# Moving y's copy to ScalarE, halving the last placement and reordering carries, queue and head of a selective-scan kernel

**Profile.** How to read it: one execution, slowest core, us unless ns; L and a number is a source line. 1 busy time by engine, 2 the same in 40 slices (tenths; PEclk the granted TensorE clock), 3 DMA queues, 4 the chain that set the end, 5 groups by cost and what they waited for, 6 DMA issues and landing times.

```text
span 790.8 us, 16970 instructions; the slowest of 8 cores (786.5 to 790.8 us)
## 1 busy us (share of the span) xinstructions
PE 662.9 (84%) x6560; PEld 346.0 (44%) x6560; DVE 697.4 (88%) x587; ACT 657.2 (83%) x990; POOL 541.2 (68%) x334
## 2 busy tenths in 40 slices
PE   2267989898899989899898988989898989899895
PEld 2222444444444545344453544444444444444363
DVE  6449999989999998989899899999989999999991
ACT  3258989798989989798998989898898989798933
POOL 7619578795959789594968969595966959521310
PEclk9996999999999999999999999999999999999996
DMA  3332121222222222222221222221222122221000
GB/s 85 79 90 77 44 59 56 62 66 57 75 53 70 62 54 67 51 80 47 71 61 55 64 58 73 52 75 50 62 67 57 58 56 72 50 68 37 24 15 14
DMA packets 72145, 46.94 MB, mean 59 GB/s; under 512 B 56057, under 2 KB 62650, under 8 KB 71994
## 3 DMA queue, kind: packets, MB, share of 16 engines
q1 hardware_dynamic: 72066, 45.87, 21.1%
HBM read 34.11 MB, written 11.73 MB: 58 GB/s over the span
## 4 chain that ended last, share of the span: by engine, by line
POOL 45%; issue 18%; PE 15%; ACT 9%; DVE 6%; SPq 4%; DMA 3%; ACTq 0%; POOLq 0%; DVEq 0%
PE y_ps L642 6%; DVE state L969 5%; POOL sp_c L352 4%; POOL sp_c L363 4%; POOL sp_t L366 4%; POOL sp_c L361 4%; POOL rstd L1144 3%; POOL delta_parts_sb L380 3%; POOL sp_c L354 3%; POOL dx_parts_sb L388 3%; POOL x L1170 3%; POOL sp_t L375 3%; POOL root_diag L1148 3%; ACT decay L784 3%; PE input_ps L603 3%
## 5 line engine op out<-in xcount | busy, mean ns | idle before, releaser
L969 DVE TENSOR_TENSOR_SCAN state<-decay,state 128x1040 f32<-128x1040 f32 x256 | 612.7, 2426 | 30.8 <-POOL state L1111 17.0
L771 ACT ACTIVATE state<-input_ps 128x1024 f32<-128x1024 f32 x248 | 276.9, 1117 | 60.6 <-PE input_ps L603 57.1
L642 PE MATMUL y_ps<-state,c_cols 128*32 128x128 f32 x3968 | 281.2, 411 | 31.0 <-DVE y_tok L985 27.8
L784 ACT ACTIVATE decay<-exponent_ps 128x1024 f32<-128x1024 f32 x252 | 261.9, 1039 | 7.3 <-PE exponent_ps L584 6.4
L584 PE MATMUL exponent_ps<-delta_rows,a_rows 128*128 128x256 bf16 x1008 | 158.8, 282 | 41.7 <-ACT decay L784 28.8
L642 PEld LDWEIGHTS y_ps<-state,c_cols 128*32 128x32 f32 x3968 | 124.9, 120 | 117.2 <-issue 86.1
L603 PE MATMUL input_ps<-dx_rows,b_rows 128*128 128x512 bf16 x504 | 160.3, 401 | 0.3 <-ACT state L771 0.2
L584 PEld LDWEIGHTS exponent_ps<-delta_rows,a_rows 128*128 128x128 bf16 x1008 | 89.3, 101 | 117.4 <-ACT decay L784 84.7
L1111 POOL COPY state<-state 128x64 f32<-128x64 f32 x56 | 19.9, 372 | 135.5 <-DVE state L969 135.5
L603 PEld LDWEIGHTS input_ps<-dx_rows,b_rows 128*128 128x128 bf16 x504 | 29.3, 98 | 110.3 <-issue 84.6
L899 ACT ACTIVATE hidden<-post_ps,hidden_bias,per_row_sb 128x128 f32<-128x128 f32 x120 | 50.1, 494 | 1.3 <-PE post_ps L739 0.9
(11 more groups left out here) (131 smaller groups left out, 641.1 us busy)
## 6 DMA issues: line engine op xcount, KB each, us to landing
b_rows<-b_parts SPq DMA_DIRECT2D x128, 72.0 KB
dx_rows<-dx_parts SPq DMA_DIRECT2D x128, 72.0 KB
delta_rows<-delta_parts SPq DMA_DIRECT2D x256, 36.0 KB
b_parts<-b_parts_sb SPq DMA_DIRECT2D x64, 48.0 KB, 1.9
dx_parts<-dx_parts_sb SPq DMA_DIRECT2D x64, 48.0 KB, 2.0
delta_parts<-delta_parts_sb SPq DMA_DIRECT2D x32, 96.0 KB, 2.2
x_in<-in_x SPq DMA_DIRECT2D x16, 128.0 KB, 2.3
x_res<-in_x SPq DMA_DIRECT2D x16, 128.0 KB, 2.2
```

The costliest lines, as they stand in the source:

```text
L642: last = mm(y_ps[32 * g:32 * g + 32, 0:P], c_cols[:, kp, t, :], state[:, kp, :, 1 + G * (2 * s + n) + g], start=(s == 0 and n == 0), stop= ...
L771: act.activation(state[:, (k + 1) % 2, :, 1 + 2 * G * s:1 + 2 * G * (s + 1)], filled[:, :].rearrange("p (t d) -> p d t", t=2 * G), ACT.Copy)\
L784: act.activation(decay[:, s % 4, :, 1:W], exponent_of(st, k, s)[:, :].rearrange("p (d t) -> p d t", t=TC), ACT.Exp).then_inc(decay_made.ha ...
L969: dve.tensor_tensor_scan(stretch, decay[:, s % 4, :, :].rearrange("p d t -> p (d t)"), stretch, 0.0, ALU.mult, ALU.add).then_inc(scanned.h ...
```

**Starting point.**

| what | value |
|---|---|
| median of 3 runs | 791.98 us (791.68 to 792.44) |
| profiled execution: time, span of its slowest core | 792.61 us, 790.8 us |
| busy VectorE (DVE) | 697.4 us, 88% |
| busy TensorE (PE) | 662.9 us, 84% |
| busy ScalarE (ACT) | 657.2 us, 83% |
| busy GpSimd (POOL) | 541.2 us, 68% |

**Computes.**

```python
x = x + ssm(layernorm(x))          # x: (32, 512, 256)
x = x + ffn(layernorm(x))

def ssm(x):
    xn = layernorm(x) * ln_w + ln_b
    dtr, B, C = split(xn @ w_xproj)            # 64 columns each
    delta = softplus(dtr @ w_dt + b_dt)        # 256 channels
    A = -exp(A_log)
    # for every token, a state of 256 channels x 64:
    h = exp(delta[:, None] * A) * h + (delta * xn)[:, None] * B[None, :]
    y = h @ C
    return (y + x * Dp) @ w_out                # x: what came in, normalised once

def ffn(x):                                    # 64 small nets of width 16
    h = relu((x @ Win + bin)[..., None] * W1 + b1)
    return (einsum('btmh,mh->btm', h, W2) + b2) @ Wout + bout
```

**Patch.** ScalarE instead of VectorE copies y out of PSUM; the last placement of a chunk is made in two halves of the channels, with a signal of its own for the second; GpSimd carries the first half of chunk 0 ahead of the last two softplus operations; the product of dt moves from slot 15 to slot 0 of the next step, and the turn of x from slot 7 to 8; SyncE's queue is reordered; in the head the weights of the output come last, and the first eight inputs stand together in slot 15.

```diff
-    WEIGHT_LOADS = 4
+    WEIGHT_LOADS = 2
-    STATS_X, NORM_X, TURN_X, SCALE_X = 0, 2, 7, 8
+    STATS_X, NORM_X, TURN_X, SCALE_X = 0, 2, 8, 9
-    FIRST_INPUTS = (4, 4, 5, 6, 8, 9, 11, 12)
+    FIRST_INPUTS = (15,) * 8
+        rest_placed = sig("rest_placed", 2)
...
+        def softplus_end(eng, st):
             eng.wait_ge(*st.of(softplus_steps, OLD, 4))
             eng.tensor_tensor(sp_t[:, :, :], sp_t[:, :, :], sp_c[:, :, :], ALU.add).then_inc(softplus_steps.handle, 1)
...
+        def dt_tile(st, slot):
+            if st.r < 0:
+                return LEAD if slot == SUM_DT and is_tile(st.r + LEAD) else None
+            return OLD if slot == 0 and st.r > 0 and is_tile(st.r + OLD) else None
...
-            loads = [sp.dma_start(dst, src).then_inc(weights_loaded.handle, 16) for dst, src in (
-                (x_proj_sb[:, :], x_proj), (wdt_sb[:, :], dt_proj), (out_proj_sb[:, :], out_proj),
-                (bout_sb[:, :], bout.to_broadcast([P, D])))]
+            sp.dma_start(x_proj_sb[:, :], x_proj).then_inc(weights_loaded.handle, 16)
+            sp.dma_start(wdt_sb[:, :], dt_proj).then_inc(weights_loaded.handle, 16)
...
                 write_b(Step(-2))
+                next_x(Step(-2))
                 load_a()
-                next_x(Step(-2))
...
-                sp.wait_ge(rows_zeroed.handle, 2)
+                sp.wait_ge(rows_zeroed.handle, 1)
                 load_dx(Step(-1), 0)
                 sp.wait_ge(*Step(-1).of(delta_written, 1))
+                sp.wait_ge(rows_zeroed.handle, 2)
...
                 write_b(Step(0))
+                sp.dma_start(out_proj_sb[:, :], out_proj).then_inc(late_weights.handle, 16)
+                sp.dma_start(bout_sb[:, :], bout.to_broadcast([P, D])).then_inc(late_weights.handle, 16)
...
+                sp.wait_ge(*st.of(delta_written, 1))
+                load_delta(Step(r + 1), 0, 0)
                 if is_tile(r - 2):
                     sp.wait_ge(*st.of(out_made, -2))
                     sp.dma_start(out[(r - 2) * P:(r - 1) * P, :], y_out[:, :]).then_inc(out_stored.handle, 16)
-                sp.wait_ge(*st.of(delta_written, 1))
-                load_delta(Step(r + 1), 0, 0)
                 if is_tile(r + 2):
                     write_dx(st)
                     write_delta(st)
+                load_delta(Step(r + 1), 0, 1)
                 if is_tile(r + LEAD):
                     write_b(Step(r + 1))
-                load_delta(Step(r + 1), 0, 1)
...
-                act.activation(state[:, (k + 1) % 2, :, 1 + 2 * G * s:1 + 2 * G * (s + 1)],
-                               filled[:, :].rearrange("p (t d) -> p d t", t=2 * G),
-                               ACT.Copy)\
-                   .then_inc(first_placed[0].handle if first_chunk(st, k) else input_placed.handle, 1)
+                placed = first_placed[0] if first_chunk(st, k) else input_placed
+                parts = 2 if s == UNITS - 1 else 1
+                for part in range(parts):
+                    ch = slice(part * (P // parts), (part + 1) * (P // parts))
+                    act.activation(state[:, (k + 1) % 2, ch, 1 + 2 * G * s:1 + 2 * G * (s + 1)],
+                                   filled[:, :].rearrange("p (t d) -> p d t", t=2 * G)[:, ch, :],
+                                   ACT.Copy).then_inc((rest_placed if part else placed).handle, 1)
...
+                        for c in range(2):
+                            if slot == y_slot(st, c, 0) and is_chunk(2 * r + c - 2):
+                                copy_y(st, c)
...
+            def copy_y(st, k):
+                act.wait_ge(*st.of(y_summed, 0, k - 1))
+                act.wait_ge(*st.of(y_turned, 0, k - 2))
+                sums = y_ps if 2 * st.r + k - 2 < CHUNKS - 1 else input_ps
+                act.activation(y_tok[:, :].rearrange("p (g q) -> p g q", g=G),
+                               sums[:, 0:P].rearrange("p (q g) -> p g q", g=G), ACT.Copy).then_inc(y_copied.handle, 1)
...
-                        for c in range(2):
-                            if UNITS * k + s == y_slot(st, c, 0) and is_chunk(2 * r + c - 2):
-                                copy_y(st, c)
...
+                            if s == UNITS // 2:
+                                dve.wait_ge(*st.of(rest_placed, 0, k))
...
                 carry(st, 0, 0)
+                if old and r >= 0:
+                    softplus_end(pool, st)
                 carry(st, 0, 1)
```

More of the change, by code:

```diff
@@ L75, in build @@
     C_RING = 4
-    STATS_X, NORM_X, TURN_X, SCALE_X = 0, 2, 7, 8
-    PROJECT, B_REST, B_MIDDLE, B_LAST, SUM_DT, TAKE_T = 13, 12, 15, 15, 15, 15
+    STATS_X, NORM_X, TURN_X, SCALE_X = 0, 2, 8, 9
+    PROJECT, B_REST, B_MIDDLE, B_LAST, SUM_DT = 13, 12, 15, 15, 15
     EXP_T, SUM_U, LN_U, RECIP_U, TURN_DX_FIRST, TURN_DX = 0, 1, 2, 3, 4, 9
     DX_REST, DELTA_FIRST = 9, 8
-    FIRST_INPUTS = (4, 4, 5, 6, 8, 9, 11, 12)
+    FIRST_INPUTS = (15,) * 8
     Y_TURN, PLACE_C = 2, 4
@@ L193, in build @@
          setup_dve, setup_act, setup_done, a_split, a_written, a_loaded, ffn_setup, ffn_biased, diag_made,
-         ffn_ready) = (
+         ffn_ready, late_weights) = (
             sig(name, 0) for name in (
@@ L197, in build @@
                 "c_zeroed", "setup_dve", "setup_act", "setup_done", "a_split", "a_written", "a_loaded", "ffn_setup",
-                "ffn_biased", "diag_made", "ffn_ready"))
+                "ffn_biased", "diag_made", "ffn_ready", "late_weights"))
         exponent_filled = sig("exponent_filled", 16)
@@ L422, in _ @@
             sp.dma_start(per_row_sb[:, :], per_row).then_inc(per_row_loaded.handle, 16)
-            loads = [sp.dma_start(dst, src).then_inc(weights_loaded.handle, 16) for dst, src in (
-                (x_proj_sb[:, :], x_proj), (wdt_sb[:, :], dt_proj), (out_proj_sb[:, :], out_proj),
-                (bout_sb[:, :], bout.to_broadcast([P, D])))]
-            assert len(loads) == WEIGHT_LOADS
+            sp.dma_start(x_proj_sb[:, :], x_proj).then_inc(weights_loaded.handle, 16)
+            sp.dma_start(wdt_sb[:, :], dt_proj).then_inc(weights_loaded.handle, 16)
             def write_a():
@@ L576, in exponent @@
                 if last_chunk(st, k) and s == 1:
-                    pe.wait_ge(*st.of(input_placed, 0, UNITS))
+                    pe.wait_ge(*st.of(rest_placed, 0, 1))
                 if st.r == 0 and k == 0 and s == 0:
@@ L598, in scan_input @@
                     pe.wait_ge(*st.of(input_placed, 0, 8 * k + s))
+                    if s == 0:
+                        pe.wait_ge(*st.of(rest_placed, 0, k))
                 if s == 0:
@@ L624, in turn_y @@
                 pe.wait_ge(*st.of(y_copied, 0, k - 1))
+                pe.wait_ge(*st.of(z_made, -1, k))
                 if k == 0:
@@ L650, in step @@
                     pe.wait_ge(a_loaded.handle, 16 * G)
+                if r == 1:
+                    pe.wait_ge(late_weights.handle, 16 * WEIGHT_LOADS)
                 if r == LAG:
@@ L697, in prepare @@
                     last.then_inc(projected.handle, 1)
-                if slot == SUM_DT and is_tile(r + LEAD):
-                    pe.wait_ge(*st.of(proj_copied, LEAD, 1))
-                    pe.wait_ge(*st.of(z_made, 0, 0))
+                tile = dt_tile(st, slot)
+                if tile is not None:
+                    pe.wait_ge(*st.of(proj_copied, tile, 1))
+                    pe.wait_ge(*st.of(z_made, tile - LEAD, 0))
                     for h in range(H2):
@@ L793, in step @@
                                 place_input(st, 1, unit, first_input_ps(unit))
-                        if slot == TAKE_T and is_tile(r + LEAD):
-                            act.wait_ge(*st.of(dt_summed, LEAD))
-                            act.wait_ge(*st.of(delta_rest, LEAD - 1))
+                        tile = dt_tile(st, slot)
+                        if tile is not None:
+                            act.wait_ge(*st.of(dt_summed, tile))
+                            act.wait_ge(*st.of(delta_rest, tile - 1))
                             for to, f in ((sp_ln, ACT.Abs), (sp_t, ACT.Relu)):
@@ L975, in step @@
                         run_finish(finish, st, UNITS * k + s)
-                if r == -1:
+                if r == -2:
                     ffn_constants()
[L980 to L986, removed]
             def place_first(s):
@@ L1017, in prepare @@
                         softplus_sum(dve, st)
+                        softplus_end(dve, st)
                 if is_tile(r + OLD) and slot == (dx_slot(st) + 1 if first_of_all(st) else DX_REST):
@@ L1165, in step @@
                     rest_of_delta(pool, st)
+                if r == LAG:
+                    pool.wait_ge(late_weights.handle, 16 * WEIGHT_LOADS)
                 if is_tile(r - 2):
```

**After the run.** The edit cost 1.4% of the run time.

The changed kernel takes 802.69 us (median of 4 runs, 802.33 to 805.25) against 792.05 us before: ratio 1.0141, 95% interval 1.012 to 1.0163. It is slower. The profiled execution took 802.51 us, with a span of 800.7 us on its slowest core, core 0, whose trace is read here (9.9 us more than the 790.8 us of before).

What follows compares the result with a forecast made beforehand. VectorE's scans were taken to set the pace in the steady part, with ScalarE close behind. From 792 us, 16 for the steps and 5 for the head came off, giving 771 us, expected between 758 and 787.

Steps and rivals of the forecast that it cites:

- The wait that was to go: Steady steps, second chunk's scan: VectorE's 1.52 us wait for GpSimd's carry, said to go nearly whole.
- the sum of 2.62 us: GpSimd, begun at 436.13: the carry stood behind it while the second chunk's scan waited 1.52 us.
- the 31 copies that leave VectorE: Steady steps: copies of y, 8.4 us in all, leave VectorE, worth 0.5 us a step.
- ScalarE's load: Rival: ScalarE sets the slots; its added 0.9 us and a product wait cost 1.0 us a step; 806 us; slower 0.13.
- The head: Before the first scan: 5 us saved, from the wait for the last weight and the preparation of first inputs.
- TensorE no longer waiting for the last weights: Head: the first product waited for the last weight until 9.79 us; some 2.4 us of that reach the first scan.
- the eight first inputs standing together: Head: other products between them are done in the earlier wait of 15.74 us; another 3 us go.
- -16 us for the steps: Steady part: some 2.0 us a step at best, half kept as 1.1 us a step, over 15 steps.

**Why the prediction was wrong.**

**The cause.** The kernel is slower because GpSimd now carries the first half of a chunk ahead of the last two softplus operations, a sum and a product; the product, which TensorE turns in slot 9 of a step's 16, so comes one scan later. TensorE waited 22.6 us for it in 14 steps, with the next exponents behind it in its list; their `decay` came late, and VectorE's waits for `decay` rose from 9.2 to 20.5 us. Its wait for `b_tok`, which needs a cast of ScalarE, rose between the first and the last scan from 8.2 to 17.1 us. With that order alone undone the kernel took 784.55 us in place of 802.69, and these two waits were 4.9 and 0.2 us; that order alone, put into the kernel before, took it from 792 to 800.59; and with the order kept but those that take the two results moved a slot later (turn, cast and rest of dx in slot 10, cast of delta in slot 9) it took 782.06. So it is not the order by itself that costs, but that engines which take the late results in a fixed slot must wait.

**The wait that was to go did go.** The forecast said that VectorE's wait for the carry, 1.52 us in a step, would go nearly whole, since the carry no longer stands behind the sum. It did: 17.0 us in all became 2.9, and in one step of each trace the stretch from the scan of slot 0 to that of slot 8 fell from 22.85 to 21.37 us.

**The step that failed: it counted what the carry was moved ahead of as free.** The forecast named the sum of 2.62 us behind which the carry stood, but put at nothing, without a reason, what it costs that this sum and the product now stand behind the carry: no term asks who waits for them. In the same step, the product was ready 0.37 us before the scan of slot 8 began in the kernel before (439.56 to 439.93), and 3.25 us after it began in the changed one (444.43 to 441.18). A carry of 0.3 us could do this because how long a GpSimd operation takes here depends on whether it meets a scan. The same half carry, 128x64 values, by its line in the trace (min/median/max in ns), first before, then after:

```profile
L1111 POOL COPY state<-state x56: 292/300/2328, 78.4 to 747.6; 128x64 f32<-128x64 f32 x56
```

```profile
L1135 POOL COPY state<-state x56: 292/2322/2447, 72.8 to 757.4; 128x64 f32<-128x64 f32 x56
```

The copy of 0.30 us is recorded with 2.3 us when it meets a scan (2.31 us), and ends about when the scan ends (at 441.06 against 440.96 in that step); the product takes 0.73 us in a gap and 2.62 against a scan. While scans run without a gap, GpSimd gets about one operation done in each: in the kernel before, beside four scans from 427.80 to 438.22, it began operations of 128x256 at 428.44, 430.78, 433.42 and 436.13, and the carry of 128x64 took its 2.34 us of such a stretch in the changed kernel. So the order of GpSimd's list decides in which scan's time a result is ready. The wait of 1.52 us that the change removes was also the gap in which GpSimd finished the product and both carries, by 1.3 us after the sum.

The Trainium skill, on its page SBUF — State Buffer, under Who interferes with whom, states that a VectorE instruction with two SBUF inputs contends with a GpSimd instruction that reads SBUF, and under Summary: rules for kernel authors that the one that comes second is blocked until the other ends. The scan has two such inputs, `decay` and `state`, and the trace agrees: the carry took 0.30 us in a gap of VectorE's and 2.34 us against a scan.

**ScalarE's added work was not the danger, and the copies were no gain.** The forecast took 0.5 us a step for the 31 copies that leave VectorE (8.4 us in all) and named ScalarE's load as the strongest way to a slower kernel, at 806 us. The time came out near that, but not by that way, so the closeness is luck. With the copies alone put back on VectorE the changed kernel took 799.32 us, still 7 us slower than before; with the order undone as well it took 783.80, against 784.55 with the copies on ScalarE. So the copies' move is worth nothing once the order is right, and costs 3.4 us while it is wrong. Moving x's turn back by a slot gave 802.51 us, no change.

**The head: right in direction, 2.1 us in place of 5.** The forecast took 2.4 us for TensorE no longer waiting for the last weights; its first product began 2.04 us earlier (7.75 for 9.79). It took 3 us more for the eight first inputs standing together; from their start to the first scan it is 13.11 us now and was 13.56, so only 0.45 came of that. Behind the first input, though, ScalarE did not follow: its cast of `b_parts_sb` now stands ahead of the first placement and waited for a DMA.

```profile
42.67 0.28 ACT L903 ACTIVATE b_parts_sb<-proj_ps 128x128 bf16<-128x128 f32 x1 [5.27 <-DMA b_parts<-b_parts_sb]
```

The first placement began at 43.45 us in place of 43.58, though TensorE began its input 1.65 us earlier (40.86 for 42.51); from that placement to the first scan it is 10.52 us in place of 12.49. How the 2.10 us divide between the two terms was not isolated.

**The sum** had -16 us for the steps and -5 for the head. With GpSimd's order undone, first to last scan is 703.75 us, 6.3 less than before, and the time is lower by 7.5: this is what the rest of the change is worth under the old order. With the takers moved a slot later instead, it is 702.72 us, 7.3 less. So the -16 us were sized too large even where the order costs nothing. There the carry's wait and the copies did leave VectorE (14.1 and 8.1 us), but its scans are recorded 10.2 us longer than before (622.9 against 612.7), and its idle time ahead of `y_out`, the last sum of a finished tile, rose from 4.5 to 17.7 us.

**Open.** Why the order costs 18.1 us in the changed kernel and about 8.4 in the kernel before was not settled; in the changed kernel TensorE's wait for the product is longer too (22.6 us against 13.9), but nothing was run that isolates the reason. Which of the takers moved by a slot matters was not separated, though ScalarE's wait for the sum alone can hardly be it: 9.6 us of it stayed with the order undone, at 784.55 us. The takers were not moved in a kernel with the old order, so a small part of their gain may be their slot's own. Why the scans are recorded longer in the changed kernel is not known either; GpSimd's order is not the reason, since with it alone in the kernel before they took 611.6 us, and with it undone in the changed kernel still 620.3. The halved placement, the dt product's slot and the reordered queue were not run alone.

**What to carry to other kernels.**

Before an operation is put ahead of others on an engine that runs its list in order, look up who takes the results of those it passes, and in which slot; a wait removed on one engine can be the gap that another one worked in. And where GpSimd works beside scans like these, which read two operands from SBUF, count its operations by the scans that they meet, not by their recorded lengths. When a result comes later for a good reason, move those that take it as well: here that turned 802.69 us into 782.06.

**What the runs showed of the hardware.**

An operation of GpSimd that met a scan not only waited for its end, it also held up the scan behind it. In the trace after, the product is recorded from 441.81 to 444.43, while the scan of slot 9, recorded with 2.77 us in place of 2.31, began at 443.84:

```profile
443.84 2.77 DVE L1000 TENSOR_TENSOR_SCAN state<-decay,state 128x1040 f32<-128x1040 f32 x1
```

So a recorded length can hold waiting, on either engine. Over all 256 scans the mean was 2,426 ns before and 2,468 in the fastest kernel of this study, 10.2 us in all; how much of that is such waiting was not separated.
